# Attention on one core: two column-tiled stretches per pair of heads, and GpSimd scales the probabilities

### What does this kernel compute?

```python
q_hk = (hidden_q @ Wq.T).reshape(b, s, H, K)              # hidden_q (2, 256, 256), H = 16, K = 128
q_big = jnp.einsum('bshk,hkq->bshq', q_hk, w_kc_q)
kv_rope = kv_c * cos[None] + _rotate_half(kv_c) * sin[None]   # (2, 512, 64)
q_r = jnp.einsum('bshq,hqr->bhsr', q_big, W_qr)
k_r = jnp.einsum('bld,hdr->bhlr', kv_rope, W_kr)
scores = jnp.einsum('bhsr,bhlr->bhsl', q_r, k_r)
attn = jax.nn.softmax(scores, axis=-1)
ctx_c = jnp.einsum('bhsl,bld->bhsd', attn, kv_rope)
ctx_lat = jnp.einsum('bhsd,hkd->bshk', ctx_c, w_kc_kv)
out = ctx_lat.reshape(b, s, H * K) @ Wo.T
```

### What does the change do?

Three things change in the attention.

- The scaling of the probabilities moves from VectorE to GpSimd. On VectorE the reciprocal of tile i-1 now stands directly behind the row maximum of tile i, and GpSimd scales tile i-1 when that reciprocal is there.
- The six column-tiled stretches of a pair become two: the whole `attend` of batch 1 with `fold_b` in tile 2, and the whole `attend` of batch 0 with `fold_r` in tile 6, the latter now for the pair after the next.
- `fold_f` becomes one matmul with a block-diagonal right-hand side of 128 columns, in place of two with half of the rows each, and its result is copied by one instruction.

The copies of ScalarE and the splits of VectorE that belong to these move with them; the tiles that carry other work are now tile 0 (`fold_f`), 1 (`fold_a`), 2, 4 (`queries`) and 6.

```diff
...
@@ -269,10 +269,21 @@
                 combine(kv[:, rows, 1, :], turned[:, rows, :], rot[:, rows, :], add).then_inc(s["rope_done"], 1)
 
 
+            def normalise(t, i):
+
+                pool.wait_ge(s["inv_made"], t * TILES + i + 1)
+                nc.gpsimd.tensor_scalar(prob[i % 4][:, :], prob[i % 4][:, :], rinv[:, i:i + 1], None,
+                                        ALU.mult).then_inc(s["normalised"], 1)
+
+            for i in range(TILES):
+                normalise(0, i)
             pool.wait_ge(s["small_loaded"], 48)
             pool.wait_ge(s["gate_hi"], 1)
             nc.gpsimd.tensor_tensor(gate_hl[:, :, 1, :], gate_raw[:, :, :], gate_hl[:, :, 0, :].bitcast(F32),
                                     ALU.subtract).then_inc(s["gate_lo"], 1)
+            for t in range(1, HP):
+                for i in range(TILES):
+                    normalise(t, i)
             for q in range(2):
                 split_lo(q, q)
             with pool.Fori(0, (NP - 1) // RING - 1) as u:
...
@@ -360,10 +371,17 @@
                         act.wait_ge(s["small_loaded"], 48)
                         copy(gate_hl[:, :, 0, :], gate_raw[:, :, :], "gate_hi")
                         nc.scalar.activation(gain[:, :], gain_raw[:, :], ACT.Tanh).then_inc(s["gain_done"], 1)
-                    if not first and i in (1, 5):
-                        copy_ctx(t - 1, i // 4)
+                    if i == 2 and not last:
+                        fold_hi(t + 1)
+                    if i == 3:
+                        if not first:
+                            copy_ctx(t - 1, 1)
+                        if not last:
+                            copy_B(t + 1)
                     if i == 6 and not last:
                         q_hi(t + 1, 0)
+                    if i == 7:
+                        copy_ctx(t, 0)
                     exponentials(t, i)
                     if i >= 2:
                         copy_probT(t, i - 2)
...
@@ -373,17 +391,11 @@
                         first_weights_hi(i // 2 - 1)
                     if last and i in (3, 5):
                         make_pick(i // 2, i // 2)
-                    if not last:
-                        if i == 2:
-                            copy_B(t + 1)
-                        if i == 3:
-                            fold_hi(t + 1)
 
             pair(0, True, False)
             with act.Fori(1, HP - 1) as t:
                 pair(t, False, False)
             pair(HP - 1, False, True)
-            copy_ctx(HP - 1, 0)
             copy_probT(HP - 1, TILES - 2)
             copy_probT(HP - 1, TILES - 1)
             act.preload_act_table(ACT.Sqrt)
...
@@ -479,8 +491,8 @@
 
             def copy_F(t):
                 hold("F_made", t + 1)
-                v.tensor_copy(foldF[:, 0, :], bank[6][:, 0:DC]).then_inc(s["F_copied"], 1)
-                v.tensor_copy(foldF[:, 1, :], bank[7][:, 0:DC]).then_inc(s["F_copied"], 1)
+                v.tensor_copy(foldF[:, :, :],
+                              bank[6][:, 0:2 * DC].rearrange("p (h d) -> p h d", h=2)).then_inc(s["F_copied"], 1)
 
             def B_split_lo(t):
                 hold("B_hi", t + 1)
...
@@ -557,48 +570,40 @@
                 hold("exp_made", t * TILES + i + 1)
                 v.reciprocal(rinv[:, i:i + 1], rsum[:, i:i + 1]).then_inc(s["inv_made"], 1)
 
-            def normalise(t, i):
-                hold("inv_made", t * TILES + i + 1)
-                v.tensor_scalar(prob[i % 4][:, :], prob[i % 4][:, :], rinv[:, i:i + 1], None,
-                                ALU.mult).then_inc(s["normalised"], 1)
-
-            def pair(t, first, last):
+            def pair(t, first, last, ahead=True):
 
                 for i in range(TILES):
-                    early = i == 0
-                    if not early:
-                        row_max(t, i)
+                    if i == 1 and not last:
+                        copy_F(t + 1)
+                    if i == 7 and ahead:
+                        copy_rT(t + 2)
+                    row_max(t, i)
                     if i:
-                        normalise(t, i - 1)
+                        invert(t, i - 1)
                     elif not first:
-                        normalise(t - 1, TILES - 1)
-                    if early:
-                        row_max(t, i)
+                        invert(t - 1, TILES - 1)
                     if i == 0:
                         q_lo(t, 1)
                     if first and i == 1:
                         K_split_lo(1)
-                    if not first and i in (2, 5):
-                        ctx_split_lo(t - 1, i // 4)
-                    if not last:
-                        if i == 0:
-                            copy_rT(t + 1)
-                        if i == 1:
-                            copy_F(t + 1)
-                        if i == 3:
+                    if i == 2 and not last:
+                        fold_lo(t + 1)
+                    if i == 3:
+                        if not first:
+                            ctx_split_lo(t - 1, 1)
+                        if not last:
                             B_split_lo(t + 1)
-                        if i == 4:
-                            fold_lo(t + 1)
-                        if i == 6:
-                            q_lo(t + 1, 0)
-                    invert(t, i)
+                    if i == 6 and not last:
+                        q_lo(t + 1, 0)
+                    if i == 7:
+                        ctx_split_lo(t, 0)
 
             pair(0, True, False)
-            with dve.Fori(1, HP - 1) as t:
+            with dve.Fori(1, HP - 2) as t:
                 pair(t, False, False)
-            pair(HP - 1, False, True)
-            ctx_split_lo(HP - 1, 0)
-            normalise(HP - 1, TILES - 1)
+            pair(HP - 2, False, False, ahead=False)
+            pair(HP - 1, False, True, ahead=False)
+            invert(HP - 1, TILES - 1)
 
 
             hold("gain_done", 1)
...
@@ -757,17 +762,15 @@
 
                 hold("rT_copied", t + 1)
                 hold("raw_a_loaded", t * 16 + 16)
-                for h in range(2):
-                    last = mm(bank[6 + h][:, 0:DC], rT[R * h:R * h + R, :], raw_a[R * h:R * h + R, 0:DC],
-                              start=True, stop=True)
-                last.then_inc(s["F_made"], 1)
+                mm(bank[6][:, 0:2 * DC], rT[:, :], raw_a[:, 0:2 * DC], start=True,
+                   stop=True).then_inc(s["F_made"], 1)
 
             def fold_a(t):
 
-                hold("F_copied", 2 * t + 2)
+                hold("F_copied", t + 1)
                 for h in range(2):
                     for c in range(NC):
-                        at = DC + h * DIM + c * P
+                        at = 2 * DC + h * DIM + c * P
                         last = mm(bank[6][:, c * P + h * DC:c * P + (h + 1) * DC], raw_a[:, at:at + P],
                                   foldF[:, h, :], start=True, stop=True)
                 last.then_inc(s["A_made"], 1)
...
@@ -841,20 +845,16 @@
                                                ident)
                 last.then_inc(s["transposed"], 1)
 
-            def attend(t, b, chunks, free=True):
-
-                if chunks[0] == 0:
-                    hold("probT_copied", t * TILES + (b + 1) * 2 * NS)
-                    if free:
-                        hold("ctx_lo", t * B + b)
-                for c in chunks:
+            def attend(t, b, free=True):
+
+                hold("probT_copied", t * TILES + (b + 1) * 2 * NS)
+                if free:
+                    hold("ctx_lo", t * B + b)
+                for c in range(NL):
                     for h in range(2):
                         last = mm(bank[4][DC * h:DC * h + DC, 0:S], kv[:, b * NL + c, 0, :], probT[b][h][:, c, :],
                                   start=(c == 0), stop=(c == NL - 1))
-                if chunks[-1] == NL - 1:
-                    last.then_inc(s["attended"], 1)
-
-            first_half, second_half = range(NL // 2), range(NL // 2, NL)
+                last.then_inc(s["attended"], 1)
 
             def project(tt, pairs):
 
...
@@ -872,41 +872,44 @@
                 if p == HP - 1:
                     last.then_inc(s["out_made"], 1)
 
-            def pair(t, first, last):
+            def pair(t, first, last, ahead=True):
 
                 for i in range(TILES):
                     if not first or i >= 2:
                         hold("exp_made", t * TILES + i - 1)
                     scores(t, i, first)
-                    if not last and i == 0:
-                        fold_r(t + 1)
                     if i >= 2:
                         transposes(t, i - 2, free=not first or i >= 4)
                     elif not first:
                         transposes(t - 1, TILES + i - 2)
                     if not last:
+                        if i == 0:
+                            fold_f(t + 1)
                         if i == 1:
+                            fold_a(t + 1)
+                        if i == 4:
```

(37 more changed lines are left out.)

### Where does the old version spend its time?

One profiled execution on the slowest core, in us unless ns is written; L12 is line 12 of the kernel. 1 busy time (PEld: TensorE's weight loads), 2 busy tenths in 40 slices (PEclk: granted clock), 3 DMA queues, 4 the chain that ended last, 5 costly groups with the idle time before them and its releaser, 6 DMA issues.

```text
span 306.8 us, 5386 instructions
## 1 busy us (share of the span) xinstructions
PE 293.5 (96%) x1674; PEld 223.6 (73%) x1674; DVE 235.7 (77%) x485; ACT 158.9 (52%) x341; POOL 68.4 (22%) x48
## 2 busy tenths in 40 slices
PE   2898999999999999999999999999999999999994
PEld 2756766667676666677899678888888888888883
DVE  2678878788787878776667987778878788878783
ACT  2458777777777868788537323333223333223311
POOL 0800000000000000024120244434444433444400
PEclk9999999999999999999999999999999999999999
DMA  7932121212120300003110454444554544553101
GB/s 238 329 91 83 41 83 38 81 38 81 37 83 9 110 0 0 0 0 105 51 53 1 116 175 150 152 153 154 163 165 140 161 158 151 166 171 120 37 0 68
DMA packets 14427, 30.33 MB, mean 99 GB/s; under 512 B 2192, under 2 KB 2960, under 8 KB 14416
## 3 DMA queue, kind: packets, MB, share of 16 engines
q1 hardware_dynamic: 14416, 30.19, 32.0%
HBM read 29.52 MB, written 0.66 MB: 98 GB/s over the span
## 4 chain that ended last, share of the span: by engine, by line
PE 88%; DVE 5%; DMA 2%; ACT 2%; POOL 1%; issue 1%; SPq 1%; DVEq 0%; ACTq 0%; POOLq 0%
PE bank L934 29%; PE bank L985 14%; PE bank L852 10%; PE bank L840 9%; PE bank L832 7%; PE bank L833 4%; PE bank L794 4%; PE bank L870 3%; DMA ctx_sb<-in_ctx 2%; PE bank L771 2%; DVE nmax L553 1%; PE bank L752 1%; PE bank L782 1%; ACT prob L329 1%; DVE in_hi L694 1%
## 5 line engine op out<-in xcount | busy, mean ns | idle before, releaser
L252 POOL TENSOR_TENSOR ffn_lo<-ffn_raw,ffn_hi 128x768 fp32r<-128x768 f32 x33 | 61.5, 1863 | 205.9 <-ACT ffn_hi L287 205.9
L424 ACT ACTIVATE probT<-bank 128x512 f32<-128x512 f32 x32 | 19.1, 598 | 80.3 <-PE bank L934 80.3
L329 ACT ACTIVATE prob<-bank,nmax 128x512 f32<-128x512 f32 x64 | 44.1, 689 | 30.3 <-DVE nmax L553 30.1
L934 PE MATMUL bank<-nT_hi,ffn_hi 128*128 128x512 f32 (+1 forms) x144 | 54.5, 378 | 0.0
L934 PE MATMUL bank<-nT_lo,ffn_hi 128*128 128x512 f32 (+1 forms) x144 | 54.2, 376 | 0.0
L934 PE MATMUL bank<-nT_hi,ffn_lo 128*128 128x512 f32 (+1 forms) x144 | 54.2, 376 | 0.0
L553 DVE TENSOR_REDUCE nmax<-bank 128x1 f32<-128x512 f32 x64 | 44.0, 688 | 12.9 <-PE bank L833 11.1
L689 DVE TENSOR_TENSOR prob<-probT 128x512 f32<-128x512 f32 x29 | 45.4, 1566 | 2.1
L840 PE MATMUL bank<-con,prob 128*128 128x128 f32 x256 | 38.8, 274 | 1.0 <-DVE prob L562 1.0
L840 PEld LDWEIGHTS bank<-con,prob 128*128 128x128 f32 x256 | 31.0, 140 | 10.5 <-issue 1.5
L287 ACT ACTIVATE probT<-bank 128x512 f32<-128x512 f32 x64 | 37.8, 590 | 1.1 <-PE bank L840 1.1
(11 more groups left out here) (119 smaller groups left out, 402.5 us busy)
## 6 DMA issues: line engine op xcount, KB each, us to landing
ffn_raw<-in_w_experts SPq DMA_DIRECT2D x33, 384.0 KB, 3.5
probT<-routed SPq DMA_DIRECT2D x60, 128.0 KB, 2.9
raw_b<-in_w_fold_b SPq DMA_DIRECT2D x8, 320.0 KB, 3.1
raw_r<-in_w_fold_r SPq DMA_DIRECT2D x8, 288.0 KB, 2.9
raw_a<-in_w_fold_a SPq DMA_DIRECT2D x8, 288.0 KB, 2.9
x_sb<-in_x SPq DMA_DIRECT2D x2, 256.0 KB, 4.6
result<-fin SPq DMA_DIRECT2D x4, 128.0 KB, 1.8
con<-in_consts SPq DMA_DIRECT2D x1, 352.0 KB, 5.4
```

Source lines behind the costliest of these rows:

```text
L252: nc.gpsimd.tensor_tensor(ffn_lo[slot][:, :], ffn_raw[slot][:, :], ffn_hi[slot][:, :].bitcast(F32), ALU.subtract).then_inc(s["w_lo"], 1)
L329: nc.scalar.activation(prob[i % 4][:, :], bank[i % 2][:, :], ACT.Exp, bias=nmax[:, i:i + 1], accum_out=rsum[:, i:i + 1]).then_inc(s["exp_m ...
L934: last = mm(dst[:, cols], w, y[:, c, cols], start=(n == 0), stop=(n == 3 * NC - 1))
```

### What were the times without the change?

| | before |
|---|---|
| time, median of 3 runs | 309.27 us (309.23 to 309.63) |
| span of the profiled execution, first to last instruction | 306.8 us |
| granted TensorE clock, mean over the span | 0.998 |
| PE busy | 293.5 us (96%) |
| VectorE (DVE) busy | 235.7 us (77%) |
| ScalarE (ACT) busy | 158.9 us (52%) |
| GpSimd (POOL) busy | 68.4 us (22%) |
| PE on the chain that ended last | 88% |

### What did the forecast say?

TensorE was taken to set attention's pace: stalls of 3.4 us less 1.7 us from merging made 1.7 us per pair, 13.6 us over 8 pairs, about 322.5 us. Range 308.5 to 335 us; chance of slower 0.81.

### Faster or slower?

Change in run time: +13.0%.

| | before | after |
|---|---|---|
| time, median of 4 runs | 309.38 us (309.23 to 309.63) | 349.57 us (348.48 to 351.55) |
| ratio, 95% interval | | 1.130 (1.126 to 1.134), slower |
| span of the profiled execution | 306.8 us | 346.7 us |
| one pair of heads, load to load of the folding weights | 16.23 us | 21.36 us |
| granted TensorE clock, mean over the span | 0.998 | 1.00 |

The change costs 40.2 us. Nearly all of it lies ahead of the experts, in the attention: the first matmul of the experts' gate starts at 157.0 us before and at 196.4 us after, 39.4 us of the 39.9 us by which the span grew. The page after, parts 1 and 2; each digit of part 2 is a fortieth of the span, so the attention is about the first 22.

A forecast was written before the change was run, and what follows sets the result against it.

The forecast's parts named there:

- The loop: Attention: from scores of tile i, transposes of tile i-1 can start after 2.36 us, against 1.23 us of TensorE work.
- the duration on GpSimd: Scaling 512 columns with one operand on GpSimd in attention: estimated at 0.75 us.
- a bound: GpSimd scaling of 512 columns: at most 1.24 us, from a two-operand row of 1.863 us for 768 columns; total near 334 us.
- Three stalls: TensorE stands about 1.13 us in each of tiles 3, 5 and 7, adding 3.4 us per pair.
- the gain: TensorE in attention: four column-tiled stretches fewer give 1.54 us per pair, 1.7 us with the cheaper key fold.
- VectorE's relief: VectorE in attention: what it is otherwise relieved of lies off the path; no gain booked.

### Why was the prediction right in direction and too low in size?

**The main cause.** The kernel got 40.2 us slower mainly because the scaling of the probabilities, 0.48 us on VectorE, takes 1.563 us on GpSimd, and starts there only when the scores and the row maximum of the following tile are done. TensorE's transposes wait for it, and the scores after next and the heavy work of the even tiles wait behind the transposes. With this move alone, in the kernel before, the time was 337.6 us, 28.4 us more than before; the merging alone cost 17.0 us, and the two overlap. With the reciprocal taken ahead of the row maximum, everything else as changed and the GpSimd instruction as long as before, the time fell from 349.6 to 323.0 us, no slower than the merged kernel with the scaling on VectorE (326.1 us).

**The loop was right.** The forecast said that the scores of tile i, its row maximum, the reciprocal and scaling of tile i-1 and the transposes of tile i-1 form a chain that TensorE cannot cover in tiles 3, 5 and 7. The chain of waits after shows these links in this order, 3.2 us from scores to transposes, and three waits of 1.6 to 1.7 us per pair behind those tiles. The forecast gave the chain 2.36 us; with the measured 1.563 us on GpSimd in place of its 0.75 us that is 3.17 us, so the other links were sized right.

**The term that failed: the duration on GpSimd.** The forecast estimated the scaling there at 0.75 us, with 1.24 us, scaled by columns from a subtraction of two operands, as a bound; the range ended at 335 us, near the sum at that bound. The instruction takes 1.563 us: the subtraction was no bound for another form of instruction. Written with two operands, the same product took 1.041 us (333.1 us in all); over half the columns it took 0.925 us (331.1 us). From these runs a pair grows by 3.5 to 3.7 us for each us of the instruction. The forecast's own sum, with 1.563 in place of 0.75 us, is three stalls of 1.94 us less 1.7 us, 4.1 us per pair and about 342 us. So the duration accounts for about 20 of the 27 us by which the forecast was low. (The forecast's sum is also misadded a little: 309.27 and 13.6 us are 322.9 us, not 322.5.)

**Three stalls were too few, and the gain was smaller.** The remaining 7 us are what the sum left out or booked too high. As the ends of matmuls are modelled, the waits are better counted from starts. Where nothing waits, as in these two rows of the kernel before, the transposes start 0.23 us behind the second matmul of the scores:

```profile
70.32 0.39 PE L833 MATMUL bank<-K_lo,Q 128*128 128x512 f32 x1
...
70.55 0.60 PE L840 MATMUL bank<-con,prob 128*128 128x128 f32 x4
```

In the changed kernel they start 2.0 to 2.1 us behind it in the three long waits and 0.6 to 0.8 us in two short ones. One of each:

```profile
99.59 0.40 PE L837 MATMUL bank<-K_lo,Q 128*128 128x512 f32 x1
...
101.59 0.66 PE L844 MATMUL bank<-con,prob 128*128 128x128 f32 x4 [1.61 <-POOL prob L275]
...
102.55 0.40 PE L837 MATMUL bank<-K_lo,Q 128*128 128x512 f32 x1
...
103.13 0.66 PE L844 MATMUL bank<-con,prob 128*128 128x128 f32 x4 [0.19 <-POOL prob L275]
```

Counted so, a pair loses 5.5 us in the long waits, a little less than three stalls of 1.94 us, as TensorE has 1.4 to 1.5 us of work beside the chain and not the 1.23 us of the forecast. It loses 0.9 us in the short waits in tiles 1 and 2, which the sum does not have: 7 us over 8 pairs. With 6.4 us lost in waits the pair grew by only 5.1 us, so the merging with the single key fold gave back about 1.3 us, and not the 1.7 that were booked: 3 us over 8 pairs. At the shorter durations the sum is low too: 327 against 331.1 us at 0.925 us, 330 against 333.1 us at 1.041 us.

**The merging helps TensorE and costs time all the same.** The late weights behind column-tiled stretches did fall, from 1.6 to 0.5 us per pair. But with the scaling left on VectorE the merged kernel took 326.1 us, 17.0 us more than before; the forecast's sum at 0.48 us would have been near 312.5 us, (3 x 0.70 - 1.7) x 8 = 3.2 us more than before. The even spread of the work over the tiles had hidden part of the softmax of each tile: before, a tile lasted about 2.03 us on average and each of the eight carried work of its own. With the products of probabilities and context cut in halves over four tiles again, the merged kernel took 318.5 us, which takes back 7.6 of the 17.0 us. Two waits of the kernel with the two merged stretches come from the order on VectorE. Its copy of the key fold, which is made in tile 0 and used in tile 1, stands on VectorE behind the scaling, the split of the queries and the reciprocal of tile 0, and TensorE stood 0.6 to 0.8 us there in each pair; in the changed kernel this wait does not occur. And in tile 0 the scaling stands behind the row maximum, where the kernel before had it ahead. What either order costs by itself was not tried.

**VectorE's relief bought nothing, as forecast.** Its busy time fell from 235.7 to 206.2 us, and its waits for scores grew from 11.1 to 66.7 us.

### What carries over to other kernels?

A step that moves to another engine is priced by a row of that engine with the same form of instruction; a row of another form is no bound, and then the range has to hold the case in which the step is twice as long. Whether the longer step costs anything is decided by what it has to wait for: count the links from the producer to the consumer, and see which of them (here another tile's row maximum) need not be in the chain. Switches of tiling that are saved by piling up work are to be weighed against the latency that this work was hiding in the tiles that it leaves.

### What did the runs show of the hardware?

GpSimd multiplies a 128x512 fp32 tile by one value per partition in 1.563 us, 128x256 in 0.925 us: about 2.5 ns for a column and 0.29 us fixed. The product of two operands, the second repeated along the columns, takes 1.041 us for 128x512, two thirds of it, and the subtraction of two full operands 1.845 us for 128x768, 2.4 ns for a column. The scaling was the same in every one of its 64 executions (1.562 to 1.568 us), those with VectorE idle beside it and those with VectorE at work for 1.48 us of it, so nothing that VectorE did beside it lengthened it.

The Trainium skill, GPSIMD Engine Reference, section 4.1 (Engine selection), says that GpSimd runs operations of one input at roughly line rate and those of two inputs about twice as slow as VectorE. Here the one-input form was the slower of the two products, 1.563 against 1.041 us, and 3.3 times as slow as VectorE's 0.48 us; the measurement decides.
